# Epsilon added on VectorE, and the slots of the chosen experts by one running sum of VectorE, in a two-layer attention and mixture-of-experts kernel

## The diff under test

VectorE adds epsilon to the variance behind its aggregation, in both layers, and GpSimd only raises to the power. The slots of the chosen experts in layer 0 came from a copy of the picks, five shifted additions (a suffix sum over 32 experts) and an addition of the token's base on GpSimd, each followed by a drain; now one scan instruction of VectorE writes a prefix sum that starts at the base, directly into the row. The slots of a token are then numbered in the other direction, which the sum over them does not see.

```diff
@@ setup, GpSimd @@
-            pool.memset(epsc[:], EPS)
...
-                pool.memset(above[m][:], 0.0)
...
             def power(l, k, t):

                 pool.wait_ge(sem(f"var{l}_{k}"), t + 1)
-                pool.tensor_tensor(vare[:, k:k + 1], stat2[:, k, 1:2], epsc[:], ALU.add)
-                pool.drain()
                 pool.tensor_tensor(rstd[:, k:k + 1], vare[:, k:k + 1], con[:, C_HALF:C_HALF + 1], ALU.pow).then_inc(sem(f"rstd{l}_{k}"), 1)
...
-            def slots_of(t, rows):
-
-                pool.tensor_copy(above[0][:, 0:E0], picks[0][:, bass.ds(t * E0, E0)])
-                pool.drain()
-                for n in range(5):
-                    pool.tensor_tensor(above[1 - n % 2][:, 0:E0], above[n % 2][:, 0:E0], above[n % 2][:, 1 << n:E0 + (1 << n)], ALU.add)
-                    pool.drain()
-                slot = rows[:, D:].rearrange("p (e n) -> p e n", n=2)[:, :, 1]
-                pool.tensor_tensor(slot, above[1][:, 0:E0], con[:, bass.ds(t + C_SLOT, 1)].to_broadcast([P, E0]), ALU.add)
...
                         if on[-4]:
-                            pool.wait_ge(sem("picks0"), i - 3)
-                            pool.tensor_tensor(scrap[:, 3:4], zeros[:, 0:1], zeros[:, 0:1], ALU.add)
-                            slots_of(i - 4, rows)
                             scatter(0, i - 4, rows, quad % 2, 0, 2)
@@ VectorE @@
             def variance(l, k, src):

                 link(dve.bn_stats(stat[:, k, 0:6], src))
-                dve.bn_aggr(stat2[:, k, :], stat[:, k, 0:6]).then_inc(sem(f"var{l}_{k}"), 1)
+                link(dve.bn_aggr(stat2[:, k, :], stat[:, k, 0:6]))
+                dve.tensor_scalar(vare[:, k:k + 1], stat2[:, k, 1:2], EPS, None, ALU.add).then_inc(sem(f"var{l}_{k}"), 1)
...
                 row = rows[:, D:].rearrange("p (e n) -> p e n", n=2)
-                link(dve.tensor_scalar(row[:, :, 0], comb[:], wsum[:, 1:2], ROUTE_SCALE, ALU.mult, ALU.mult))
+                dve.tensor_scalar(row[:, :, 0], comb[:], wsum[:, 1:2], ROUTE_SCALE, ALU.mult, ALU.mult)
+                link(dve.tensor_tensor_scan(row[:, :, 1], ones[:, 0:E0], picks_t, con[:, bass.ds(t + C_SLOT, 1)], ALU.mult, ALU.add))
```

More of the change, by code:

```diff
@@ L174, in build @@
         vare = sb("vare", [P, 3])
-        epsc = sb("epsc", [P, 1])
         rstd = sb("rstd", [P, 3])
@@ L197, in build @@
         new1, nxt1, now1 = sb("new1", [P, 2]), sb("nxt1", [P, 2]), sb("now1", [P, 2])
-        above = [sb(f"above{j}", [P, 2 * E0]) for j in range(2)]
         ids1 = sb("ids1", [P, 1], U32)
```

## What the kernel has to compute

```python
x = x + L0_xattn(layernorm(x), ctx, ctx, ...)      # layernorm: (x - m) / sqrt(v + 1e-5)
x = x + L0_ffn(layernorm(x), ...)                  # 32 experts, 8 per token
x = x + L1_xattn(layernorm(x), ctx, ctx, mask, ...)
x = x + L1_ffn(layernorm(x), ...)                  # 8 experts, 2 per token; has a norm of its own

# L0_ffn
scores = sigmoid(h @ gate_w.T); sc = scores + gate_bias
gidx = top_k(sum of the top 2 of each group of 4 in sc, 4)
tki = top_k(where(group chosen, sc, 0), 8)
tkw = scores[tki] / (sum + 1e-20) * 2.5
routed = sum over the 8 chosen experts e of tkw[e] * ((silu(h @ w_gate[e].T) * (h @ w_up[e].T)) @ w_down[e].T)
```

## Baseline

| what | before |
|---|---|
| median of the timed runs (lowest, highest) | 1311.72 us (1308.32, 1312.35) |
| the profiled execution's own time, its span | 1309.35 us, 1307.5 us |
| TensorE matmul busy | 1075.1 us (82%) |
| VectorE busy | 585.6 us (45%) |
| ScalarE busy | 471.3 us (36%) |
| GpSimd busy | 532.1 us (41%) |
| share of the chain that ended last: issue, PE, POOL, POOLq, DVE | 40%, 22%, 20%, 7%, 4% |
| layer 0, a middle tile: epsilon addition and power of the tile's other norm start at | 238.90 us, 240.69 us |
| layer 0, two of the last bodies: their first scatters start at | 343.36 us, 360.66 us |

### One profiled run, no edit

One profiled execution on the slowest core, in us unless ns is written; L12 is line 12 of the kernel. 1 busy time (PEld: TensorE's weight loads), 2 busy tenths in 40 slices (PEclk: granted clock), 3 DMA queues, 4 the chain that ended last, 5 costly groups with the idle time before them and its releaser, 6 DMA issues.

```text
span 1307.5 us, 25868 instructions
## 1 busy us (share of the span) xinstructions
PE 1075.1 (82%) x6792; PEld 929.6 (71%) x6793; DVE 585.6 (45%) x2117; ACT 471.3 (36%) x1251; POOL 532.1 (41%) x884
## 2 busy tenths in 40 slices
PE   3999776888524999999995899999885699999995
PEld 2887665676313777777774788888774599999995
DVE  2256544565431566566662466766665111111111
ACT  2576453644001222222220766656642122222221
POOL 2025646556653555555551134444425122222221
PEclk9699887988556999999997999999875799999998
DMA  6133332432264555455554334433311666666666
GB/s 230 49 126 126 103 112 96 130 127 99 81 214 136 152 155 156 155 158 149 160 154 169 115 127 135 138 134 133 94 42 42 176 182 181 181 181 181 181 181 189
DMA packets 98220, 184.13 MB, mean 141 GB/s; under 512 B 15696, under 2 KB 61648, under 8 KB 95696
## 3 DMA queue, kind: packets, MB, share of 16 engines
q1 hardware_dynamic: 75504, 131.30, 33.4%
q0 software_dynamic: 19776, 48.98, 11.7%
q10 hardware_dynamic: 2880, 3.17, 0.7%
HBM read 124.66 MB, written 60.83 MB: 142 GB/s over the span
## 4 chain that ended last, share of the span: by engine, by line
issue 40%; PE 22%; POOL 20%; POOLq 7%; DVE 4%; DVEq 3%; DMA 1%; ACT 1%; SPq 1%; ACTq 0%
PE ps L967 10%; POOL lists L432 8%; PE ps L961 4%; POOL acc L509 4%; PE ps L1176 4%; DVEq L659 3%; POOLq L419 2%; POOL slots L499 2%; POOL rstd L420 2%; POOLq L438 2%; DVE negmax L776 2%; POOLq L441 2%; PE ps L975 2%; PE ps L991 1%; POOL x_res L457 1%
## 5 line engine op out<-in xcount | busy, mean ns | idle before, releaser
L432 POOL DMA_INDIRECT lists<-hrows,gpos x160 | 159.4, 996 | 64.8 <-issue 64.8
L967 PE MATMUL ps<-arena 128*128 (+1 forms) x588 | 143.6, 388 | 13.1 <-DMA arena<-in_wsd 13.1
L499 POOL DMA_INDIRECT slots<-probsT,ids x144 | 140.0, 972 | 33.4 <-issue 32.1
L991 PEld LDWEIGHTS ps<-vv,probsT 128*128 128x128 f32 x1024 | 144.5, 210 | 12.1 <-issue 7.9
L967 PEld LDWEIGHTS ps<-asT,arena 128*128 128x128 f32 x1184 | 146.0, 195 | 7.5 <-issue 2.0
L967 PE MATMUL ps<-asT,arena 128*128 128x128 f32 x1184 | 146.8, 278 | 2.9 <-DMA arena<-in_w 2.9
L991 PE MATMUL ps<-vv,probsT 128*128 128x17 f32 x1024 | 136.3, 267 | 0.0
L1202 PE MATMUL ps<-arena,probsT 128*128 x576 | 136.2, 379 | 0.0
L967 PEld LDWEIGHTS ps<-arena 128*128 128x128 f32 x588 | 107.4, 193 | 25.4 <-issue 12.8
L1009 PE MATMUL ps<-con,probs 128*128 128x128 f32 x512 | 90.2, 304 | 39.9 <-ACT probs L529 39.3
L1202 PEld LDWEIGHTS ps<-arena,probsT 128*128 128x128 f32 x576 | 103.9, 190 | 11.1
(11 more groups left out here) (209 smaller groups left out, 1863.6 us busy)
## 6 DMA issues: line engine op xcount, KB each, us to landing
arena<-in_w SPq DMA_DIRECT2D x152, 256.0 KB, 2.9
arena<-lists SPq DMA_DIRECT2D x152, 160.0 KB, 2.5
arena<-slots SPq DMA_DIRECT2D x16, 1024.0 KB, 6.1
arena<-in_we SPq DMA_DIRECT2D x16, 768.0 KB, 5.5
arena<-in_w SPq DMA_DIRECT2D x16, 512.0 KB, 4.1
arena<-lists SPq DMA_DIRECT2D x39, 134.0 KB, 2.1
ctxk<-in_ctx SPq DMA_DIRECT2D x32, 128.0 KB, 2.2
ctxv<-in_ctx SPq DMA_DIRECT2D x32, 128.0 KB, 2.4
```

The costliest lines, as they stand in the source:

```text
L432: pool.indirect_dma_start(out=lists[l], out_offset=bass.IndirectOffsetOnAxis(ap=gpos[odd][:, k:k + 1], axis=0), in_=rows[:, 0:ROWS[l]], in ...
L499: pool.indirect_dma_start(out=slots, out_offset=bass.IndirectOffsetOnAxis(ap=ids0[:, 2 * j + k:2 * j + k + 1], axis=0), in_=yo0[j][:, k * ...
L967: mm = pe.matmul(dst, lhs(c), rhs(c), start=c == 0, stop=c == KC - 1)
L991: mm = pe.matmul(AV[:, hd * VW:(hd + 1) * VW], probsT[:, g % 2, n, :], vv[:, hd, :], start=True, stop=True)
```

## On the chip

The edit saved 4.8% of the run time.

The changed kernel takes 1248.27 us (median of 4, 1241.48 to 1254.55) against 1311.12 us before (a fourth run joined the three whose median was 1311.72 us): ratio 0.9523, interval 0.9468 to 0.9577. The forecast was 1260 us, in a range of 1238 to 1285 us.

What follows compares the result with a forecast made beforehand. GpSimd's instructions and drains were taken to bound layer 0's attention stage, until TensorE's chain takes over. 35 to 40 us for some ten tiles and about 15 us for the last bodies: 1311.7 less about 52, 1260 us, range 1238 to 1285.

Steps and rivals of the forecast that it cites:

- what set the pace: Layer 0's attention and routing stage: GpSimd sets the pace, 20.4 us a tile, while TensorE is busy 16.3 us.
- drains held GpSimd: Layer 0, each tile: copy, six additions, epsilon addition and their drains leave GpSimd, together 7.3 us.
- a part of the gain would not reach the end: Layer 0: GpSimd would need about 13 us a tile, but TensorE's chain holds it at 16.5 to 17.5 us.
- both paces: Layer 0, some ten tiles: from 20.4 us or more to 16.5 to 17.5 us each, 35 to 40 us saved.
- the floor for TensorE: Layer 0: TensorE busy 32.6 us in two tiles, 16.3 us each, at a granted clock of 0.91.
- the last tiles: Layer 0's last five bodies, GpSimd's alone at 17.3 us: each loses 3 us, some 4.7 us, about 15 us more.
- one term: Layer 0, copy to index addition: 3.15 us a tile, 0.2 us kept, as the drain behind the index still waits.
- layer 1: Second layer's stage: power up to 1.7 us earlier, three epsilon operations of about 0.25 us on VectorE; within 3 us.
- The rival: Both layers: VectorE's added 0.8 us a tile lengthens the chain, 32 tiles cost about 15 us, 1327 us; chance slower 0.03.

## Review

### Why the prediction was right, and where its sizes were off

**Right: what set the pace.** The prediction said that GpSimd's own stream of instructions and drains, not TensorE, set the pace of layer 0's attention stage, and that both parts of the change lay on that path. That is the main cause of the measured outcome: with epsilon moved alone the kernel took 1264.2 us, with the slots moved alone 1260.1 us, against 1306.4 us for the kernel before beside them, and with both 1248.3 us against 1311.1 us. Nearly all of it lies in layer 0's attention stage, which ended 56.6 us earlier.

**Right: drains held GpSimd.** The prediction counted the drains between the removed instructions into what GpSimd would save. In the stage the removed instructions were busy for 36 us, and the idle time in front of the power and the slot additions, which was nearly all drain, was 83 us. Putting 22 one-element additions with a drain behind each back ahead of the powers of the changed kernel gave 1268.3 us, the same additions without drains 1250.0 us. A drain that comes right behind indirect scatters held GpSimd for about 1.5 us, where the same drain ahead of the first scatters was over in 0.1 us (the first addition at 58.20 us, its power at 58.53 us). The traces also show what such a drain waits for. A scatter's last transfer was usually recorded as landed 2.5 us after the scatter began to issue, and in the kernel before, behind each of the 28 drains of layer 0 that held GpSimd for over 1 us ahead of a power or a shifted addition, be it 1.5 or 5.4 us, the next instruction started 0.2 to 0.5 us after the last landing of the scatters issued before it. The Trainium skill, "Perfetto Trace Analysis", section "DMA Instruction — SWDGE (GPSIMD)", says that the profile ends such an instruction when the descriptors are generated, not when the data has moved. By that, the trace agrees: the scatter's issue shows 0.96 us, and its landing comes 2.5 us after its start.

**Right: a part of the gain would not reach the end.** The prediction put GpSimd's need at about 13 us a tile and said that the pace would pass to TensorE and its chain. All but two of the middle tiles took 15.6 to 16.5 us, GpSimd waited 108 us for VectorE instead of 63 us, and the two parts, which alone bring 42.2 and 46.3 us, bring together 54 to 63 us in the medians. In a middle tile of 16.0 us GpSimd's own work and drains took 14.1 us, and TensorE was busy for 14.7 us at the full clock. Moving VectorE's wait for landed scatters behind its maxima left the stage at 233.0 us against 233.4 us, so that wait isn't the new limit of the usual tile. That TensorE rather than VectorE is the fuller part of the new chain is not shown: in that tile VectorE waited for another engine for only 1.94 us.

**Wrong in size: both paces.** The estimate was 16.5 to 17.5 us a tile instead of 20.4 us, and 35 to 40 us for some ten tiles. The first nine intervals between index additions took 194.2 us before and 153.0 us after: 41 us. So the total came out nearly right, with some luck. The old pace had been read from one tile of 20.4 us, where the nine took 21.6 us on average. The new average, 17.0 us, lies in the range only because one tile of 22.2 us holds a stall that the prediction did not know of; the usual tile took 16.0 us. The step that was mis-sized is the floor for TensorE, taken as 16.3 us from its busy time in two slow tiles at a granted clock of 0.91. In the changed kernel the same number of instructions, 111 a tile, was busy for 14.7 us at 1.00, and 16.3 x 0.91 is 14.8 us. Busy time at a lowered clock is no floor. The Trainium skill, "Perfetto Trace Analysis", section "Identifying the Most-Contended Engine", advises against matmul busy time as a measure of headroom and names the share of peak FLOPs and the weight loads' busy share instead. The weight loads too went from 14.1 us a tile (28.16 us in two) to 12.4 us, so here the clock mattered more than the choice between the two rows.

**Nearly right: the last tiles.** For the bodies with little TensorE work the prediction took off 3 to 4.7 us each from 17.3 us, 15 us in all; five bodies at 3 us alone make 15, so its own terms come to more. The last six intervals went from 102.8 us to 81.9 us, 21 us, 2.5 to 5.0 us each. Of these 4 us came back, as the last index addition stood 9.9 us ahead of the last scatter before and stands 13.9 us ahead of it now: a long drain of 4.8 us follows it, where the last body before had one of 4.15 us ahead of it, behind the copy of the picks. That leaves 17 us, of which the prediction had 15. With the 41 us of the tiles ahead of them, less 1.5 us by which the first index addition came later, that is the 56.6 us of the stage. The lines below are from the changed kernel's GpSimd timeline, its last two bodies.

```profile
319.03 0.21 POOL L418 TENSOR_TENSOR gpos<-pos,zeros 128x8 uint32<-128x8 uint32 x1
...
331.56 0.22 POOL L418 TENSOR_TENSOR gpos<-pos,zeros 128x8 uint32<-128x8 uint32 x1
336.62 0.98 POOL L426 DMA_INDIRECT lists<-hrows,gpos  x1 [4.84 <-issue]
```

**Off in one term, at little cost.** The prediction kept only 0.2 us of the slots' part for the index addition and left the drain behind it as it was. That drain grew: scatters waited 61.8 us for issue in the stage instead of 44.2 us, since the wait that the drain behind the copy had taken up now fell there. GpSimd's own need in a middle tile was 14.1 us, not 13.

**Right: layer 1.** Within 3 us was foretold for layer 1; from first to last index addition it took 219.4 us instead of 220.2 us. There GpSimd lost 48 epsilon additions and 21 us of idle time behind their drains as well, and VectorE's waits for the power fell from 16.6 us to 2.8 us, yet the stage hardly moved: drains of GpSimd cost nothing where GpSimd doesn't set the pace.

**Not seen: a slower kernel by VectorE.** The rival said that VectorE's added work would lengthen both layers and give 1327 us. It put 0.8 us in each of 32 tiles at about 15 us, where the product is 26 us. The kernel became faster, and VectorE was busy for 600.0 us instead of 585.6 us. What this costs inside the new 16 us tile of layer 0 was not isolated.

### What to carry to other kernels

When an engine looks 40% busy but its idle time is ended by nothing but itself, its drains may set the pace; read the gap in front of each instruction behind a drain, and compare it with the same gap where no indirect DMA was issued before. Moving tiny operations off such an engine pays mostly by their drains, not by their work, and only until the next engine's pace is reached: here 89 us of separate gains became 54 to 63 us. For the floor that stops the gain take TensorE's busy time from a stretch at the full clock.

### What the runs showed of the hardware that was not expected

Some drains behind scatters took not 1.5 but 3.6 to 5.4 us, five of them in layer 0 before. In all five the last scatter landed 4.6 to 6.4 us after it began to issue, instead of 2.5 us, and each began 0.4 to 1.9 us after SyncE's queue had issued a 768 KB load of expert weights (at 250.99 us, for the drain from 251.37 to 255.40 us). No drain behind scatters of that kernel that began so soon after such a load was short. That these loads delay the scatters was not tried by a run that moves them.

One stall stands in the traces of both kernels. In the changed kernel VectorE ends a step at 156.17 us and starts the next maxima at 162.47 us, TensorE stands still behind it, and its clock falls. The profile puts the wait down to landed scatters, but the scatters that VectorE has to wait for there are those of the step before; the last of them began to issue at 142.35 us and had landed by 146.3 us. What lies in the gap is the first jump back of VectorE's loop over four steps: its branch at 156.2 us, and the next instruction of its queue at 162.4 us. The lines are from the changed kernel's timeline and from the view of the loop's line.

```profile
142.35 0.96 POOL L426 DMA_INDIRECT lists<-hrows,gpos  x1 [0.30 <-issue]
...
156.02 0.15 DVE L657 TENSOR_SCALAR vare<-stat 128x1 f32<-128x1 f32 x1
...
162.47 2.48 DVE L759 TENSOR_REDUCE negmax<-ps 128x4 f32<-128x512 f32 x4 [6.30 <-DMA lists<-hrows,gpos]
163.20 1.14 ACT L510 ACTIVATE probs<-ps,negmax 128x128 f32<-128x128 f32 x4 [8.23 <-DVE negmax L759]
...
164.39 1.12 PE L992 MATMUL ps<-con,probs 128*128 128x128 f32 x4 [6.59 <-ACT probs L510]
```

```profile
L252 DVEq COMPARE_BRANCH  x2: 59/68/76, 156.2 to 228.9; - x2
L252 DVEq FUSED_REGOPS  x1: 70/70/70, 162.4 to 162.4; - x1
```

In the kernel before the same branch stands at 163.3 us and VectorE goes on at 169.3 us. The traces of both kernels and of all six other runs have this gap at this branch, of 3.7 to 6.1 us. At the loop's end, at 228.9 us, VectorE went on 0.1 us after its branch. In the changed kernel with VectorE's wait for scatters moved, the gap stayed, at 5.7 us. What VectorE waits for behind the branch was not tried.

TensorE then stood still for 6.6 us, and the four transposes behind it took 1.12 us where they take 0.66 us at the full clock. Two stretches of the changed kernel, the first without a stall and the second with this one, show the granted clock behind the busy times:

```profile
113.00:129.00 16.00, 14.32 (x110) 12.11 (x109) 11.04 (x45) 10.12 (x31) 9.93 (x12) 1.00 0.46 150
145.00:167.00 22.00, 14.49 (x101) 12.15 (x101) 11.00 (x45) 9.75 (x29) 9.93 (x12) 0.83 0.33 111
```

Over the whole stage the mean granted clock rose from 0.82 to 0.90, and TensorE's busy time for about 1765 instructions fell from 275.3 to 262.5 us. So part of the gain may have come by the clock, as TensorE stood still less often; its share in the 57 us was not separated.
